# Expert numbers read one per tile by ScalarE, row maximum products behind the weighted sums, and another set of places

## The diff under test

ScalarE's groups of register loads (`load.1` to `load.7`) go; `load.0` reads the first two numbers, and behind the activations of each tile the number of the tile two further on is read. TensorE makes the row maximum products of place 4 right behind the weighted sums, ahead of the remaining score blocks. The tables of places, and the counts of score blocks made ahead in each step, are replaced by others; the amount of work is the same.

```diff
 FIRST_AT = {'mean.0': 3,
- 'mean.1': 4,
+ 'mean.1': 3,
  'var.0': 7,
- 'var.1': 9,
+ 'var.1': 8,
...
- 'kp.0': 12,
- 'q.1': 13,
+ 'kp.0': 11,
+ 'q.1': 14,
...
- 'kp.1': 18,
- 'v.0': 21,
+ 'kp.1': 16,
+ 'v.0': 19,
...
-MAX_MORE = ((3, 4, 7, 4, 3, 5, 7, 4, 5, 2, 3, 2), (4, 3, 3, 4, 5, 3, 3, 6, 9, 2, 3, 0), (5, 4, 1, 4, 7, 1, 5, 3, 5, 1, 1, 2),
...
+MAX_MORE = ((3, 4, 7, 4, 3, 5, 6, 4, 5, 2, 4, 2), (4, 3, 3, 4, 5, 4, 4, 5, 9, 1, 3, 0), (5, 5, 0, 4, 7, 1, 5, 3, 5, 1, 0, 2),
...
     for j in range(GH):
         order += [f"s{u}.{s}.{j}"] + more[j:j + 1]
-    return order + more[GH:] + [use for of, j in heads_in(u, s, 4) for use in row_uses(of, [j])]
+    return order + [use for of, j in heads_in(u, s, 4) for use in row_uses(of, [j])] + more[GH:]
...
                         weighted(*((u, s - 1) if s else (u - 1, STEPS - 1)))
+                    for of, j in heads_in(u, s, 4):
+                        max_rows(of, j)
                     for of, n in more[GH:]:
                         maxima(of, n)
-                    for of, j in heads_in(u, s, 4):
-                        max_rows(of, j)
...
 ACT_AT = {
...
-             "load.2": (3, 3), "moved.2": (5, 4), "load.3": (12, 1), "moved.3": (11, 1), "load.4": (11, 0),
-             "moved.4": (12, 4), "exp.0": (-6, 0), "load.5": (16, 0), "moved.5": (17, 2), "load.6": (18, 4),
-             "moved.6": (17, 4), "load.7": (16, 3)},
+             "tokens.1": (1, 4), "moved.0": (0, 2), "exp.1": (2, 4), "moved.1": (1, 4), "moved.2": (6, 4),
+             "moved.3": (11, 1), "moved.4": (13, 0), "exp.0": (-7, 4), "moved.5": (17, 3), "moved.6": (18, 0)},
...
+LOADED_AHEAD = 2
...
-            def load(k):
-
-                g, t0, n = LOAD_TILES[k]
-                act.wait_ge(place_step[g], EXPERT_STEP)
-                for t in range(t0, t0 + n):
-                    picked[g, t] = nc.scalar.value_load(expert[g][:, t:t + 1], min_val=0, max_val=E - 1)
+            def load_expert(g, t):
+
+                if t == 0:
+                    act.wait_ge(place_step[g], EXPERT_STEP)
+                picked[g, t] = nc.scalar.value_load(expert[g][:, t:t + 1], min_val=0, max_val=E - 1)
...
                     elif step == "load":
-                        load(n)
+                        for t in range(LOADED_AHEAD):
+                            load_expert(0, t)
...
                 if tile_at(g):
                     hidden(*tile_at(g))
+                    if tile_at(g + LOADED_AHEAD):
+                        load_expert(*tile_at(g + LOADED_AHEAD))
```

More of the change, by code:

```diff
@@ L222 @@
 GLOBAL_STEPS = UNITS * STEPS
-MAX_AHEAD = ((0, 1), (1, 1), (4, 1), (9, 1), (10, 1), (11, 2), (12, 1), (13, 1), (14, 2), (15, 1), (18, 1), (19, 1), (24, 2),
[3 rows of a table removed]
-MAX_MORE = ((3, 4, 7, 4, 3, 5, 7, 4, 5, 2, 3, 2), (4, 3, 3, 4, 5, 3, 3, 6, 9, 2, 3, 0), (5, 4, 1, 4, 7, 1, 5, 3, 5, 1, 1, 2),
[L228 to L232, removed]
+MAX_AHEAD = ((0, 1), (1, 1), (4, 1), (6, 1), (9, 1), (10, 1), (11, 2), (12, 1), (14, 2), (15, 1), (18, 1), (19, 1), (24, 2),
[4 rows of a table added]
+MAX_MORE = ((3, 4, 7, 4, 3, 5, 6, 4, 5, 2, 4, 2), (4, 3, 3, 4, 5, 4, 4, 5, 9, 1, 3, 0), (5, 5, 0, 4, 7, 1, 5, 3, 5, 1, 0, 2),
+ (1, 4, 3, 1, 3, 4, 4, 4, 3, 4, 4, 1), (3, 4, 7, 4, 8, 0, 3, 5, 1, 0, 3, 2), (2, 4, 0, 4, 2, 3, 4, 3, 5, 6, 3, 0),
+ (6, 3, 2, 3, 5, 3, 2, 5, 5, 0, 2, 0), (0, 0, 0, 0, 0, 0, 0, 0, 0, 0, 0, 0))
+ROWS_AT = ((None, None, None, (5, 0)), ((6, 0), (9, 0), (11, 0), (13, 4)), ((17, 4), (19, 4), (22, 4), (23, 4)),
+ ((27, 4), (29, 4), (33, 4), (37, 0)), ((41, 0), (45, 4), (47, 4), (49, 0)), ((54, 4), (55, 0), (58, 4), (63, 4)),
+ ((64, 0), (68, 0), (71, 0), (71, 4)), ((77, 0), (78, 4), (83, 0), (84, 4)))
 def heads_table():
@@ L334 @@
 ACT_AT = {
[3 rows of a table removed]
[3 rows of a table added]
              "high.0": (2, 3), "middle.0": (4, 4), "high.1": (6, 3), "middle.1": (7, 4)},
[3 rows of a table removed]
[3 rows of a table added]
              "exp.0": (6, 2)},
[5 rows of a table removed]
[3 rows of a table added]
 }
 POOL_AT = {
-    (1, 0): {"normalise.0": (3, 0), "normalise.1": (5, 0), "rest.0": (5, 4), "rest.1": (6, 0), "low.0": (6, 4),
+    (1, 0): {"normalise.0": (1, 4), "normalise.1": (5, 0), "rest.0": (5, 0), "rest.1": (6, 0), "low.0": (6, 4),
              "low.1": (7, 4)},
@@ L353 @@
              "low.1": (5, 0)},
[L354 to L357, removed]
+    (1, 1): {"normalise.0": (2, 0), "rest.0": (3, 0), "normalise.1": (3, 4), "low.0": (4, 4), "rest.1": (4, 4),
+             "low.1": (7, 0)},
+    (0, 2): {"normalise.0": (2, 0), "normalise.1": (4, 0)},
+    (1, 2): {"number.0": (-10, 0), "normalise.0": (-9, 4), "scatter.0": (-3, 4), "scatter.1": (-2, 0)},
 }
 PLACES = 5
-SUMS_AT = (((6, 3), (7, 3), (8, 2), (9, 4)), ((12, 3), (13, 3), (14, 0), (15, 4)), ((18, 4), (19, 3), (20, 3), (18, 4)),
[4 rows of a table removed]
+SUMS_AT = (((6, 3), (7, 3), (8, 2), (9, 4)), ((12, 3), (13, 3), (14, 0), (16, 0)), ((18, 4), (19, 3), (20, 3), (18, 4)),
[4 rows of a table added]
  ((96, 3), (97, 1), (97, 1), (97, 4)))
 DVE_SCALES = UNITS - 1
+LOADED_AHEAD = 2
 TILE_START = 3
```

## The program it belongs to

```python
def reference(x, ...):                                  # x: 16 x 128 x 60 x 108
    h = _L0_tok_ref(x, W, b)                            # 7x7 convolution, stride 3: 720 tokens of 128
    h = h + _L0_attn_ref(_layernorm(h), ...)            # 8 heads of 16, rope on q and k
    h = h + _L0_ffn_ref(_layernorm(h), ...)
    return h

def _L0_attn_ref(x, ...):
    q, k, v = jnp.split(x @ qkv_w.T + qkv_b, 3, axis=-1)
    ...
    weights = jax.nn.softmax(einsum('bqhd,bkhd->bhqk', q, k) * scale, axis=-1)
    return einsum('bhqk,bkhd->bqhd', weights, v).reshape(b, l, c) @ out_w.T + out_b

def _L0_ffn_ref(x, ...):
    # a second attention with Wq, Wk, Wv, Wo, then
    h = _layernorm(x + o, ln1_g, ln1_b)
    t = h.reshape(b * s, d)
    probs = jax.nn.softmax(t @ gate_W + gate_b, axis=-1)
    idx, gw = jnp.argmax(probs, axis=-1), jnp.max(probs, axis=-1)
    hid = jax.nn.gelu(jnp.einsum('nd,edf->enf', t, W1) + b1[:, None, :])   # 8 experts, 128 -> 512
    out_all = jnp.einsum('enf,efd->end', hid, W2) + b2[:, None, :]         # 512 -> 128
    out = jnp.einsum('ne,end->nd', one_hot(idx), out_all) * gw[:, None]
```

## Where the time went without the edit

| what | value |
|---|---|
| time, median of 3 | 474.26 us (474.22 to 478.49) |
| time of the profiled execution | 479.48 us |
| its span, slowest core (core 5) | 477.7 us |
| spans of the other cores | 461.6 to 472.3 us |
| granted TensorE clock, mean of the cores | 0.965 to 0.979 |
| TensorE busy | 429.8 us (90%) |
| VectorE busy | 327.0 us (68%) |
| ScalarE busy | 292.6 us (61%) |
| GpSimd busy | 132.8 us (28%) |
| chain that ended last, by engine | PE 55%, queue of SyncE 13%, DVE 9%, ACT 7%, issue 6% |

### Profiler output for the unedited kernel

How to read it: one execution, slowest core, us unless ns; L and a number is a source line. 1 busy time by engine, 2 the same in 40 slices (tenths; PEclk the granted TensorE clock), 3 DMA queues, 4 the chain that set the end, 5 groups by cost and what they waited for, 6 DMA issues and landing times.

```text
span 477.7 us, 9552 instructions; the slowest of 8 cores (461.6 to 477.7 us)
## 1 busy us (share of the span) xinstructions
PE 429.8 (90%) x2898; PEld 288.5 (60%) x2898; DVE 327.0 (68%) x713; ACT 292.6 (61%) x698; POOL 132.8 (28%) x252
## 2 busy tenths in 40 slices
PE   6999999999899989999999999999999806878794
PEld 3999889985444545555455455555553403878793
DVE  1799986997888985786888858878961412444342
ACT  3345333216558867898878699777889721445462
POOL 2000322016334221343221532122121340244354
PEclk9999999999999998999999999999999965699998
DMA  8970702333003333003342013379100126061110
GB/s 209 307 251 3 238 1 45 68 71 68 0 1 64 67 61 132 0 2 71 72 98 83 2 27 71 71 135 215 33 1 1 29 86 148 21 141 29 27 33 26
DMA packets 22995, 35.92 MB, mean 75 GB/s; under 512 B 6107, under 2 KB 17276, under 8 KB 22882
## 3 DMA queue, kind: packets, MB, share of 16 engines
q1 hardware_dynamic: 21538, 32.23, 27.3%
q0 software_dynamic: 1408, 3.09, 2.3%
HBM read 23.36 MB, written 6.30 MB: 62 GB/s over the span
## 4 chain that ended last, share of the span: by engine, by line
PE 55%; SPq 13%; DVE 9%; ACT 7%; issue 6%; DMA 3%; another core or an unknown queue 2%; POOL 2%; ACTq 1%; DVEq 1%; POOLq 0%
PE ring L763 34%; SPq L687 12%; PE CV L763 10%; PE O L763 10%; DVE rm L1394 3%; ACT P L1146 3%; DMA big<-w_conv 2%; DMA stack_second<-parts 1%; PE CV L944 1%; DVE qk L1377 1%; DVE sq L1371 1%; ACT P L1178 1%; DVE x_parts L1298 1%; ACTq L1224 1%
## 5 line engine op out<-in xcount | busy, mean ns | idle before, releaser
L1394 DVE TENSOR_REDUCE rm<-ring 120x1 f32<-120x360 f32 x384 | 181.6, 525 | 32.0 <-PE ring L763 30.1
L1146 ACT ACTIVATE P<-ring 120x360 f32<-120x360 f32 x384 | 154.3, 474 | 36.5 <-PE ring L763 32.1
L763 PE MATMUL ring<-big 96*120 96x360 bf16 (+1 forms) x384 | 98.5, 328 | 1.8 <-ACT big L1138 0.5
L763 PE MATMUL ring<-stack_second 96*120 96x360 bf16 (+1 forms) x384 | 96.6, 330 | 3.7 <-DMA stack_second<-parts 2.1
L763 PEld LDWEIGHTS ring<-stack_second 96*120 96x120 bf16 (+1 forms) x384 | 47.2, 132 | 49.5 <-issue 26.0
L763 PEld LDWEIGHTS ring<-big 96*120 96x120 bf16 (+1 forms) x384 | 48.0, 132 | 36.6 <-issue 19.3
L1670 POOL CAST rmp<-rm 120x6 bf16<-120x6 f32 x96 | 20.1, 209 | 121.7 <-DVE rm L1403 96.7
L1178 ACT ACTIVATE P<-ring,b 128x120 f32<-128x120 f32 x104 | 28.9, 364 | 24.5 <-PE ring L763 17.7
L763 PE MATMUL O<-P,v_second 120*32 120x360 f32 x384 | 39.0, 478 | 4.0 <-issue 3.2
L763 PE MATMUL O<-P,v_first 120*32 120x360 f32 x384 | 39.0, 478 | 0.0
L763 PE MATMUL ring<-x_parts,wch 128*128 128x360 f32 x196 | 38.3, 344 | 0.0
(11 more groups left out here) (158 smaller groups left out, 583.5 us busy)
## 6 DMA issues: line engine op xcount, KB each, us to landing
raw<-x SPq DMA_DIRECT2D x12, 570.0 KB, 6.2
big<-parts SPq DMA_DIRECT2D x96, 45.0 KB, 2.1
stack_second<-parts SPq DMA_DIRECT2D x96, 45.0 KB, 2.1
w<-c_w SPq DMA_DIRECT2D x16, 256.0 KB, 5.8
big<-w_conv SPq DMA_DIRECT2D x6, 448.0 KB, 9.8
tile_rows<-sorted_rows SPq DMA_DIRECT2D x5, 483.8 KB, 8.3
sorted_rows<-c_empty SPq DMA_DIRECT2D x1, 1935.0 KB, 19.6
sorted_rows<-c_empty SPq DMA_DIRECT2D x1, 1209.4 KB, 22.3
```

The costliest lines, as they stand in the source:

```text
L763: return nc.tensor.matmul(out_ap, lhsT, rhs, start=start, stop=stop, skip_group_check=True, **kw)
L1146: nc.scalar.activation(P[n % NP][:, j % 2, :], half(use)[0:KB, :], ACT.Exp, scale=SCALE).then_inc(read[slot(use)], 1)
L1394: nc.vector.tensor_reduce(rm[u % 2][:, n // 2, n % 2:n % 2 + 1], half(use)[0:KB, :], AX.X, ALU.max).then_inc(read[slot(use)], 1)
```

## On the chip

Faster: a run takes 1.6% less time than it did.

The changed kernel takes 467.92 us (median of 5 runs, 467.15 to 471.58). The ratio to the kernel before is 0.984, with a 95% interval of 0.9803 to 0.9876: 1.6% faster, or 7.6 us of 475 us, with an interval of 5.9 to 9.4 us. Run beside it, the kernel before had a median of 477.06 us in 5 runs (474.22 to 481.47), and the ratio leaves out the longest of these, a run in the slower state of the chip. The profiled execution took 469.6 us, with a span of 467.8 us on its slowest core, now core 3.

The account below looks back on a forecast made before the run. TensorE was taken to set the pace in the attention units, and ScalarE's expert-number reads to be on the path in the end tiles. Gains 1.67 + 0.93 + 1.0 = 3.6 us took 474.26 to 470.7 us, range 467.3 to 474.6.

Parts of the forecast that it names:

- Six reads in a row ahead of a tile's activations: Expert tiles: ScalarE's six reads, 0.45 us each, stand before the next tile's activations; TensorE's 1.67 us idle counted as gained.
- One read for each tile is free: Expert tiles: one 0.45 us read goes between two tiles' activations, where ScalarE otherwise waits for TensorE; counted as free.
- The strongest way to the other side: Expert tiles: 26 single reads, 11.7 us in all, delay activations; TensorE waits 5 us in all, end near 476 us.
- One late copy of moved rows: Expert tiles: ScalarE's copy of the fifth moved group stands ahead of ready activations; moving it behind them gains 0.93 us.
- The rest of the stage, counted as nothing: Expert tiles: no gain beyond 1.67 and 0.93 us; earlier six-number reads fall while ScalarE waits for the output projection.
- Attention units and the convolution before them: All units and the convolution before them: new places return part of TensorE's gaps, four convolution steps start earlier; 1.0 us.

## Review

### Why the prediction was right in its direction and too small in its size

The forecast was 470.7 us, a gain of 3.6 us; measured were 467.92 us and a gain of 7.6 us by the ratio (5.9 to 9.4). The main cause of the gain is the tile stage at the end, from ScalarE's first activation of the first tile to its last of the last: on the cores of the die without stalls it went from 54.3 to 49.7 us, 4.6 us. With single reads (one expert number read behind each tile's activations, and no groups) and the new places of the moved rows' products and copies put together into the kernel before, and nothing else, it went to 50.1 us and the whole kernel to 0.991 of its time (0.9875 to 0.9943; 4.3 us of 475). The tiles are counted from 0 here.

- *Six reads in a row ahead of a tile's activations, a gap of 1.67 us in TensorE's work, gained by reading one number for each tile.* Right. With the single reads alone that gap was gone, and the stage took 52.7 us, 1.6 us less. The price of a read was misread, though. The stretch that was taken for six reads, at 0.45 us each, holds five; the first of the six had begun 0.75 us before the last activation ended. A read takes 0.54 us.
- *One read for each tile is free.* Right, and with more room than was claimed. With each of the 26 reads made twice the stage took 49.8 us, the same. The strongest way to the other side, 26 reads that cost 5 us, did not show. The reason given, that a read fits into ScalarE's idle time between two tiles, was too narrow: a read begins 0.36 us after the tile's first activation and runs beside the others.
- *One late copy of moved rows, a gap of 0.93 us, gained by the copy's new place.* The gap went with the whole change, but this step failed as an account of it. The 0.93 us was read on a core with stalls; on the four cores without them it was 0.72 to 0.78 us. And it had two causes one behind the other: four reads, and then a copy that waited for rows not yet moved. With the copies' places alone the stage took 54.1 us, 0.2 us less, and the gap was still 0.58 us, behind the reads; with the reads alone it was 0.67 us, behind the copy. Only both edits took it away.
- *The rest of the stage, counted as nothing.* Missed. A third gap of 0.87 us stood one tile behind the 1.67 us, at tile 15, where a copy waited ahead of ready work, and four reads stood behind it, ahead of tile 16. With the reads alone the 0.87 us remained; with the copies' places alone it went, and the four reads cost 0.48 us at tile 16. Each gap also cost more than its idle time: in the kernel before, the starts of TensorE's groups of eight are 0.88 us apart, and 1.77, 2.72 and 1.92 us apart at the three gaps, together 3.8 us for 3.3 us of idle time. The last 0.8 us of the 4.6 are spread over the stage, and no run isolates them.
- *Attention units and the convolution before them, 1.0 us.* Right in kind, too small. With the old tables of places, four kernels took medians of 270.1 to 271.1 us for the units, with the new ones three took 269.2 to 269.4, some 1.6 us less over all their cores and 1.3 to 1.6 us less where cores of the same die are compared. The gain shows in 28 steps that took 77.3 to 77.8 us before and 75.7 to 76.0 us after, of which some 0.7 us is two score blocks that are now made elsewhere. It comes from the tables: with the row maximum products put back behind the other blocks, the units took 269.4 us. Which of the moved entries brings it was not tried. Of the convolution's steps five start one or two taps earlier and one starts a tap later, where the prediction said four earlier; what they bring was not tried either.

The stages give 4.6 + 1.6 = 6.2 us, within the measured interval and at its lower end; whether the remaining 1.4 us is real, the spread of the runs leaves open. The error was thus in the sum: for the tile stage it held 2.6 us, two gaps at their idle time, where three gaps cost 3.8 us and the stage gave 4.6. The two causes behind the first gap made the account of it wrong, and not the sum, since the change removes both.

The Trainium skill (DMA: Bandwidth & Descriptors, the section "Latency and other measured facts") gives a floor of about 600 ns for a tensor load. The reads here are under it: one takes 0.28 us for the load and 0.15 us for the register operation behind it, 0.54 us from one to the next, and the measurement decides. By the page's figure, as an estimate, six reads would have been 3.6 us, where the trace shows 3.3, from 442.95 to 446.24 us.

### What to carry to other kernels

An engine that runs its work in order can be late for two reasons in a row, and the profile names only the one that ended last: before pricing a fix, ask what else stands ahead of the same instruction, and try the fixes together as well as singly (here 1.6 and 0.2 us alone, 4.2 us together). Register reads spread over the periods of a pipeline cost nothing here, and the same number of them in groups ahead of ready work idled TensorE: ScalarE's sequencer, which makes them, runs 0.75 us ahead of the activations' end, and what does not fit into that lead and the 0.65 us of waiting behind it delays the next tile. When one of two fixes is tried alone, a neighbouring wait can take the place of the one that it removes (0.48 us for 0.87 us here). A copy belongs in an engine's order behind the work that is ready before it, not ahead of it.

### What the runs showed of the hardware that was not expected

ScalarE stops for several microseconds on cores of one die, at the end of the units and again a few tiles later, with no releaser on the same core in the profile ("remote"), and on the cores of the other die it does not. Core 5 of the kernel before, and then core 3 of the kernel after:

```profile
391.45 0.47 ACT L1152 ACTIVATE o_sb<-O 128x360 f32<-128x360 f32 x1 [6.25 <-remote]
...
420.49 1.12 ACT L1178 ACTIVATE P<-ring,b 128x120 f32<-128x120 f32 x4 [2.99 <-remote]
```

```profile
387.52 0.47 ACT L1152 ACTIVATE o_sb<-O 128x360 f32<-128x360 f32 x1 [5.85 <-remote]
...
418.28 1.11 ACT L1178 ACTIVATE P<-ring,b 128x120 f32<-128x120 f32 x4 [4.69 <-remote]
```

The copy that waited 6.25 us waits 1.04 us on the four cores of the other die. So it was in each of the seven profiled executions: in four of them cores 4 to 7 stalled (before, and in three of the experiments), in three of them cores 0 to 3 (after, and in two of the experiments). Among the tiles each of the four cores stood still for 3.0 to 6.5 us; at the end of the units most did, and some waited only 1.3 to 2.2 us. No core of the calm die had such a wait, though two had one of 3.4 and 3.6 us there behind TensorE, and one of the stalled cores always set the time of the kernel. Both stalls fall in the time of the indirect transfers of GpSimd, which the calm cores issue as well; that these delay something that ScalarE needs, such as its instructions, is a guess, and no run here tests it.

The second surprise is that ScalarE's sequencer starts to read registers 0.36 us after a tile's first activation starts, 0.75 us before its last one ends, so that 26 further reads of 0.54 us, 14 us in all, left the tile stage at 49.8 us.
